# Token blocks loaded in quarters, and VectorE steps reordered at the layer changes

## The edit

`load_next`, which reads a token block of layers 4 to 6, issues four loads of 2048 columns each (512 KB) where it issued one of 8192 columns (2 MB), and the waits for a block count four times as far. At a change of layer VectorE's `sum_2(n0)`, a weight sum of the new layer, goes behind the closing sums `close7(g0)` and `close7(g1)` of the old. In the pair ahead of the first nested one of products 5 and 2 (`new`), `inner_22(q, 1)` goes ahead of the token and weight sums of the next pair, and `token_sum(N, 5, 3)` and `token_sum(N, 2, 1)` go behind `sum_2(n1)`.

```diff
-                e.wait_ge(s_next[b], 16 * (s - 3))
+                e.wait_ge(s_next[b], 64 * (s - 3))
...
                     if N <= QL:
                         sum_5(n1)
-                        sum_2(n0)
                     close7(g0)
                     close7(g1)
                     if N <= QL:
+                        sum_2(n0)
                         sum_2(n1)
                         form_3(s + 1)
                         first_sums(N)
...
                     gate_21(g1)
                     sum_5(n1)
+                    if x1 and new:
+                        inner_22(q, 1)
                     if new:
                         token_sum(N, 5, 2)
                     if xn:
                         inner_sum(N, 5, 1)
                         inner_sum(N, 5, 2)
-                    if x1:
+                    if x1 and not new:
                         inner_22(q, 1)
...
-                    if xn:
+                    if xn and not new:
                         token_sum(N, 5, 3)
                     sum_7(g1)
                     sum_2(n0)
-                    if new:
-                        token_sum(N, 2, 1)
                     close6(g1)
                     if xn:
                         inner_12(N, 5)
                     sum_2(n1)
                     if xn:
                         inner_sum(N, 2, 1)
+                    if new:
+                        token_sum(N, 5, 3)
+                        token_sum(N, 2, 1)
                     close7(g1)
...
             def load_next(s, b):
-                o = BLK[b] * 8192
-                e.dma_start(block(s, b), dram[SRC[s]][:, o:o + 8192]).then_inc(s_next[b], 16)
+                for i in range(0, 8192, 2048):
+                    o = BLK[b] * 8192 + i
+                    e.dma_start(block(s, b)[:, i:i + 2048], dram[SRC[s]][:, o:o + 2048]).then_inc(s_next[b], 16)
```

## The program it belongs to

```python
xn = layernorm(x)                        # 8192 x 2048
# branch 1
xz = xn @ W_in.T; x1, z = split(xz)      # 4096 each
x1 = x1 @ conv_w.T                       # 4096 -> 4096
a = (x1 * D * silu(z)) @ W_out.T         # 4096 -> 2048
# branch 2
h1 = relu(xn @ W1.T + b1)
h2 = relu(h1 @ W2.T + b2)
b = h2 @ W3.T + b3
out = x + a + b
```

## Baseline

| | |
|---|---|
| time, median of 3 runs | 1743.23 us |
| the profiled execution: time, span of its slowest core | 1746.27 us, 1744.6 us |
| spans of cores 0 to 7 | 1727.7, 1743.3, 1729.5, 1742.8, 1740.5, 1727.2, 1744.6, 1728.4 us |
| TensorE busy (core 6) | 1689.9 us, 97% |
| VectorE busy | 1294.7 us, 74% |
| ScalarE busy | 362.2 us, 21% |
| mean DMA rate | 177 GB/s |
| granted TensorE clock of core 6 in 1540 to 1580 us | 0.87 |

### One profiled run, no edit

The page is one execution under the profiler, slowest core; times in us unless marked ns, Lnnn a source line. Parts: engine busy times, 40 slices in busy tenths (PEclk is TensorE's granted clock), DMA queues, the critical chain, the costliest instruction groups (busy, mean ns, idle before and its releaser), DMA issues.

```text
span 1744.6 us, 31761 instructions; the slowest of 8 cores (1727.2 to 1744.6 us)
## 1 busy us (share of the span) xinstructions
PE 1689.9 (97%) x10131; PEld 999.5 (57%) x10248; DVE 1294.7 (74%) x1897; ACT 362.2 (21%) x743; POOL 125.3 (7%) x168
## 2 busy tenths in 40 slices
PE   5999999999999999999999899999999999979998
PEld 3566666666666545656666446666666456634564
DVE  6977777777878787867777667777776857647775
ACT  4222233333444200000000012222212011100111
POOL 0000000000000100000000000000000111101111
PEclk9999999999999999999999999999999999989999
DMA  8456655555455843766668634444447668886773
GB/s 289 139 159 164 170 170 168 150 155 170 144 184 170 264 146 121 222 190 204 207 206 271 222 121 153 139 156 156 147 157 277 155 160 179 207 242 145 144 168 76
DMA packets 79215, 308.34 MB, mean 177 GB/s; under 512 B 9168, under 2 KB 9168, under 8 KB 75856
## 3 DMA queue, kind: packets, MB, share of 16 engines
q1 hardware_dynamic: 53424, 197.68, 36.5%
q0 software_dynamic: 23360, 74.98, 16.8%
q10 hardware_dynamic: 2272, 33.65, 6.8%
HBM read 239.69 MB, written 74.97 MB: 180 GB/s over the span
## 4 chain that ended last, share of the span: by engine, by line
PE 91%; DMA 4%; DVE 3%; issue 2%; ACT 0%; DVEq 0%; SPq 0%; ACTq 0%
PE ps L740 60%; PE ps L778 29%; DMA sW<-W 3%; PE ps L714 2%; DVE sF L994 1%; DMA sW<-TS 1%; DMA sF<-X 1%; DVE sST L961 0%; PE ps L698 0%; DVE sM L1216 0%; DVE sW L1022 0%; DVE sM L1138 0%; DVE sW L1017 0%; DVE sW L1027 0%; DVE sF L1086 0%
## 5 line engine op out<-in xcount | busy, mean ns | idle before, releaser
L740 PE MATMUL ps<-sF,sW 128*128 128x512 bf16 (+1 forms) x5115 | 1173.9, 380 | 19.7 <-DVE sM L1185 8.6
L740 PEld LDWEIGHTS ps<-sF,sW 128*128 128x128 f16 x5232 | 512.4, 98 | 567.4 <-issue 22.0
L778 PE MATMUL ps<-sF,sW 128*128 128x256 f16 (+1 forms) x3512 | 435.3, 273 | 1.7 <-DVE sW L1022 1.6
L778 PEld LDWEIGHTS ps<-sF,sW 128*128 128x128 f16 x3512 | 343.1, 98 | 95.4 <-issue 4.0
L778 PE MATMUL ps<-sW 128*128 128x256 bf16 x1248 | 159.1, 273 | 6.6 <-DMA sW<-TS 4.1
L1007 DVE TENSOR_TENSOR sW<-sW 128x1024 f16<-128x1024 f16 x230 | 149.2, 682 | 0.1
L1075 DVE TENSOR_TENSOR sW<-sW 128x1024 f16<-128x1024 f16 x208 | 138.4, 686 | 7.0
L778 PEld LDWEIGHTS ps<-sW 128*128 128x128 f16 x1248 | 121.5, 98 | 37.8 <-issue 9.7
L1027 DVE TENSOR_TENSOR sW<-sW 128x2048 f16<-128x2048 f16 x48 | 58.5, 1223 | 88.6 <-PE ps L740 88.6
L1593 ACT ACTIVATE ps<-ps 128x256 f32<-128x256 f32 x118 | 43.4, 368 | 349.9 <-PE ps L778 300.7
L1616 ACT ACTIVATE sM<-ps 128x512 f32<-128x512 f32 x94 | 56.0, 596 | 244.4 <-PE ps L740 128.0
(11 more groups left out here) (63 smaller groups left out, 912.3 us busy)
## 6 DMA issues: line engine op xcount, KB each, us to landing
sW<-W SPq DMA_DIRECT2D x128, 512.0 KB, 5.6
sW<-WC SPq DMA_DIRECT2D x64, 512.0 KB, 6.0
sW<-TS SPq DMA_DIRECT2D x56, 512.0 KB, 5.1
sW<-WX SPq DMA_DIRECT2D x32, 512.0 KB, 7.2
sW<-WZ SPq DMA_DIRECT2D x32, 512.0 KB, 6.9
sW<-WO SPq DMA_DIRECT2D x32, 512.0 KB, 6.2
OUT<-sM POOLq DMA_DIRECT2D x62, 256.0 KB, 5.7
ZS<-sM POOLq DMA_DIRECT2D x16, 512.0 KB, 6.5
```

The lines of the kernel that those rows point to most:

```text
L740: mm = e.matmul(ps[bank][:], w[:, k * 128:(k + 1) * 128], x[:, k * TH:(k + 1) * TH], start=(m in (5, 2, 1) and k == 0), stop=(k == nk - 1) ...
L778: mm = e.matmul(ps[bank][:, lo:lo + 256], w[:, k * 128:(k + 1) * 128], x[:, k, :], start=(start and k == 0), stop=(k == n - 1), skip_group ...
```

## Timing with the edit

Slower: a run takes 0.63% more time than it did.

The changed kernel takes 1757.25 us (median of 6 runs) beside 1745.49 us (median of 6) of the kernel before; the ratio is 1.0063, 95% interval 1.0045 to 1.0081, or about 11 us slower. Two of the six executions of each kernel ran slower at a lower granted clock, and the ratio compares the other four of each. In the profiled execution (1753.44 us) the cores span 1738.2, 1749.5, 1740.2, 1751.8, 1748.6, 1738.9, 1751.5 and 1741.4 us: the four that ended at 1727 to 1730 us are 10 to 13 us later, the other four 6 to 9 us.

A forecast was written before the change was run, and what follows sets the result against it. TensorE, busy for 97% of the span, was taken to set the end, so only its waits could be won. Gains of 6 to 8, about 3 and 2 us were summed as 1743 less 12, giving 1731 us, range 1724 to 1740.

The forecast's parts named there:

- Weights sooner: Around the change into layer 6, weights on q1 land in some 10 to 15 us in place of 26.0.
- The step behind it: DMA engines alternate between queues by packet: weights got about a fifth of the bytes, about half with 4 KB pieces.
- The 8.6 us wait for the closing sum: TensorE's longest wait on the slowest core, for VectorE's closing sum behind sum_2; 6 to 8 us expected back.
- The total bytes stay, so the last block should land about when it did: At a layer change, the last token block's landing time should stay about the same, as total bytes stay.
- Waits at the change into layer 4: TensorE's shorter waits there on the slowest core, one of two for TS included; about 3 us expected back.
- twelve more issues per change: ScalarE's added load issues at each layer change, expected to fall into its idle time, as it is busy for 21%.
- The three moved steps: VectorE steps touching the 1.6 us wait for L1022 ahead of the first nested pair and its neighbours; 2 us counted.
- Closing sums ahead of `sum_2`: At a layer change on VectorE, moving the closing sum ahead alone buys little: the next product also needs sum_2.
- The strongest way to the other side: Blocks at half the bandwidth land 5 us later at each of three changes; form_3, form_4 and TensorE wait; about 1750 us.

The follow-up runs named there:

- half loads: The changed kernel with two loads of 1 MB per token block in place of four quarter loads; ratio 1.0023 to the kernel before.

## Looking back

### Why the prediction was wrong

The main cause of the 11 us is that the token blocks of the new layer land later once they are loaded in quarters, since weight loads, some of which nobody needs yet, then take DMA time from them. At the change into layer 6 the four blocks took 58.6 us from the first issue to the last landing in place of 44.2, in the mean of the cores. Held back until the blocks were in, four loads of weights not needed yet (2 MB) at each change brought the changed kernel from 1.0063 to 0.9990 of the time before, with all else of the change left in. The quarter loads alone cost 0.45% (about 8 us), the three moved steps alone 0.13% (2.3 us).

- Weights sooner: right, and as large as forecast. 10 to 15 us to landing were expected around the change into layer 6; core 6 measured 13.2 us in place of 26.0. The step behind it, that weights get about a fifth of the two queues' bytes with 2 MB loads and half with quarters, was right too: with both queues busy on core 6 they moved 280 and 279 packets in 20 us before (1.02 MB of weights, 4.05 of blocks), and 234 and 231 in 8 us after (0.87 and 0.85 MB). The 8.6 us wait for the closing sum went, as forecast. The Trainium skill (DMA: Bandwidth & Descriptors, "Queues, rings and completion order") has each DMA engine take turns between queues packet by packet; the equal numbers of packets agree with that.
- "The total bytes stay, so the last block should land about when it did": this is the step that failed. The sum of bytes says when all of them have landed, not which come last. Before, the blocks' packets (14.6 KB in the mean) were four times those of the weights (3.7 KB), so turn by turn the blocks got most of the bytes. With equal packets, weights issued later overtook them: on core 6 a weight load issued at 1528.6 us landed at 1542.2, ahead of seven quarters issued before it. The longest landing there went from 31.7 to 39.3 us, and the last quarter was issued 7.5 us later than the last block had been, so the blocks were in 15.1 us later (both counted from the first issue). `form_4` idled 5.61 us for it, and TensorE waited 4.8 us behind that. That the bytes went to weights was forecast; that they were missing from the blocks was not followed to its end.
- Of what overtook, part was of no use yet: the pair after next's weights. Held back, the longest landing of a quarter fell from 38.5 to 33.3 us in the mean of the cores, and every wait for a block ended. The blocks were in 53.5 us after the first issue, against 58.6; the rest of the delay, up from 44.2, is not due to these four loads, and it cost TensorE no wait for a block.
- Waits at the change into layer 4, forecast to fall by 3 us on the slowest core: they went from 5.1 to 5.3 us on core 6, and from 2.2 to 4.8 us in the mean of the cores. The cores that had not waited there before now did.
- That twelve more issues per change fall into ScalarE's idle time: wrong. An issue took 0.33 us before; of the quarters, three together took 14.38 us on core 6, and the copy behind them kept TensorE waiting for 6.5 us. A share of 21% busy says nothing of a step that stands behind an issue that doesn't return. The same page of the Trainium skill ("Issuing engines are not separate DMA queues") calls the time to start a DMA usually small beside the DMA; here 14.38 us of issues stood beside a median landing of 28.3 us.
- That second wait did not set the time of the changed kernel, though. With the four weight loads held back, an issue still held ScalarE for 8.7 us on core 6, and the waits for ScalarE's copies at layer 6 grew from 4.6 to 6.6 us in the mean, yet the loss was gone. With the last block issued behind the copy, the wait for this copy ahead of layer 6 was zero on all cores, and the time stayed at 1.0054 (1.0034 to 1.0074): TensorE waited for the third block in its place, 9.8 us where it had been 1.7 in the mean, because it came there earlier and because that block landed 41.3 us after its issue where it had been 34.9.
- The three moved steps, counted as 2 us won: they lost 2.3 us. In the first nested pair of layer 3 the old waits of 4.6 us became others of 5.0, and in each of layers 4, 5 and 6, where TensorE had not waited, it now waits 0.7 us for `token_sum(N, 2, 1)`, which had been moved behind `sum_2(n1)`. The prediction looked at the one place with a wait and not at the three where the same order had been tight and free.
- Closing sums ahead of `sum_2`, said to buy little alone: no run shows a gain. With whole loads TensorE waits for `sum_2` itself, 6.8 us in the mean of the cores at the change into layer 6, where before the change it had waited 6.3 us for `sum_2` or the closing sum behind it.
- The strongest way to the other side was named, with blocks 5 us late at each of three changes and about 1750 us, and it is nearly what happened, at two of them: at the change into layer 5 TensorE waited 0.1 us in the mean. The range, which ended at 1740 us, left it out on the strength of the sentence on total bytes.

What stays open: the run with whole loads and all the new orders took 1.0033, of which the moved steps explain 0.13%; the rest was not isolated. The size of the gain from half loads at the change into layer 4 (4.8 to 2.5 us of waits) was not split between shorter issues and bandwidth. And the kernel before was not run with the four weight loads held back, so what holding them is worth without quarters is not known; no core waited for a block there.

### What to carry to other kernels

Where several DMA queues were busy here, each moved the same number of packets, so the size of the packets set the share of the bytes. Before giving one stream a better share, list what else is in flight with its time of need, and hold back what nobody needs yet. Removing one of two waits in series shows nothing by itself: a wait taken from ScalarE came back at a block behind it, and only the run that made the blocks land in time told which of the two set the end. A short step that stands behind DMA issues can come late however idle its engine is. Check steps moved for one tight place at every other place that runs the same order.

### What the runs showed of the hardware that was not expected

- With three queues busy, each moved the same number of packets, whatever their size: in 20 us of the kernel before (core 6) blocks 279, weights 280 and stores 280, at 14.5, 3.6 and 1.8 KB; in 8 us of the changed kernel 231, 234 and 236, at 3.7, 3.7 and 1.8 KB; and with half loads (core 0, 1536 to 1552 us) 339, 338 and 340, at 7.3, 3.7 and 1.8 KB.
- An issue on ScalarE's queue can take 0.33 us or over 10. For the 8 MB of blocks of layer 6 the longest issue of a core took 5.8 to 10.9 us with 16 loads of 512 KB, 0.8 to 1.1 us with 8 loads of 1 MB (2.2 us at layer 4) and 0.33 to 0.41 us with 4 loads of 2 MB. The bytes are the same in all three, so the stall goes by the number of loads or of packets; which of the two was not tried.
- Whether bytes in smaller packets cost more time of the DMA engines is not shown. In the 60 us around the change into layer 6 on core 6 the block queue took 5.2% of the engines per MB before and 5.7% after, 10% more; but the weight queue, whose packets did not change, took 7% more per MB as well (5.7 and 6.1%).
